# Masking the transposed probabilities for eight heads at once instead of four, with new instruction orders

### What does this kernel compute?

```python
q = apply_rope((x @ Wq) by heads); k = apply_rope(x @ Wk); v = x @ Wv
allowed = (i - j >= 0) & (i - j < 128)
attn = softmax(q k^T * hd**-0.5 + mask(allowed))
x = layernorm(x + (attn @ v) @ Wo + bo)
# weights of the MLP rounded to fp8; 512 -> 1536 -> 512
x = layernorm(x + (silu(x @ gate_w * gate_scale) * (x @ up_w * up_scale)) @ down_w * down_scale)
```

### What does the change do?

One PM step now masks two quarters (eight heads, 2048 columns) where it masked one (1024 columns), so a tile has two PM steps instead of four. It waits for the split of the second of its two quarters, and PW waits for two masks. The steps of all five engines are in new orders. In the diff the orders are cut to the first lines of FIRST and to parts of ORDER.

```diff
 FIRST = {
     "tensor": """
-        XT.0:0 XT.1:0 KV:0 Z.6:0 Q.0:0 Q.1:0 KX:0 Z.2:0 SC:0 KB:0 KT:0 S.0.0:0 S.0.1:0 S.0.2:0 PT.0.0:0 S.0.3:0
+        Z.1:0 XT.0:0 XT.1:0 Q.0:0 SC:0 Z.4:0 Q.1:0 KV:0 KX:0 KB:0 Z.5:0 KT:0 S.0.0:0 S.0.1:0 S.0.2:0 PT.0.0:0 S.0.3:0
...
 ORDER = {
     "tensor": """
-        U.7:3 WO.0:2 G.8:3 KB:1 KT:1 PT.1.0:2 DN.4:3 U.8:3 PT.1.1:2 DN.5:3 G.9:3 PT.1.2:2 DN.6:3 U.9:3 PT.1.3:2 G.10:3
-        U.10:3 PV.1:2 PW.1:2 S.0.0:1 G.11:3 WO.1:2 S.0.1:1 U.11:3 DN.7:3 X1T.0:2 DN.8:3 S.0.2:1 DN.9:3 X1T.1:2 DN.10:3
...
-        U.4:2 PT.0.1:1 XT.1:0 DN.1:2 G.5:2 S.1.2:1 U.5:2 DN.2:2 PT.0.2:1 KV:0 S.1.3:1 G.6:2 U.6:2 PT.0.3:1 Q.0:0 KX:0
-        Q.1:0 PV.0:1 DN.3:2 PW.0:1 G.7:2
+        U.7:3 WO.0:2 DN.3:3 PT.1.0:2 G.8:3 U.8:3 PT.1.1:2 DN.4:3 G.9:3 PT.1.2:2 DN.5:3 U.9:3 PT.1.3:2 DN.6:3 G.10:3
+        KB:1 U.10:3 PV.1:2 KT:1 PW.1:2 G.11:3 S.0.0:1 WO.1:2 S.0.1:1 DN.7:3 U.11:3 X1T.0:2 DN.8:3 S.0.2:1 DN.9:3
...
+        XT.1:0 S.1.1:1 G.4:2 U.4:2 PT.0.1:1 KV:0 S.1.2:1 DN.1:2 DN.2:2 PT.0.2:1 KX:0 S.1.3:1 G.5:2 U.5:2 G.6:2 U.6:2
+        PT.0.3:1 Q.0:0 PV.0:1 Q.1:0 PW.0:1 G.7:2
...
     "vector": """
...
-        A2.4:2 S.1.2:1 YN.1:3 PT.0.2:1 S.1.3:1 PM.0.0:1 VL:1 PM.0.1:1 PM.0.2:1 PT.0.3:1 PM.0.3:1 KV:0 Q.0:0 A1.5:2
-        R.1.1:1 A1.6:2 A2.5:2 Q.1:0 R.1.2:1 O3.0:1 A2.6:2 KH:0 LN1.0:1 A1.7:2 LNS.0:1 PT.1.0:1 A2.7:2 PM.1.0:1
-        PT.1.1:1 A1.8:2 PM.1.1:1 R.1.3:1 A2.8:2 PT.1.2:1 VB:0 PM.1.2:1 PT.1.3:1 A1.9:2 PM.1.3:1
...
+        YS.1:3 A2.4:2 PT.0.2:1 S.1.3:1 YN.1:3 KV:0 PT.0.3:1 PM.0.0:1 A1.5:2 R.1.0:1 R.1.1:1 PM.0.1:1 R.1.2:1 Q.0:0
+        A2.5:2 A1.6:2 Q.1:0 O3.0:1 A1.7:2 KH:0 A2.6:2 LN1.0:1 R.1.3:1 PT.1.0:1 A2.7:2 LNS.0:1 PT.1.1:1 A1.8:2 A2.8:2
+        PT.1.2:1 PM.1.0:1 PT.1.3:1 PM.1.1:1 A1.9:2 A2.9:2
...
-        pt_masked = signal("pt_masked", 8)
+        pt_masked = signal("pt_masked", 4)
...
-                        wait(pe, pt_masked, g, 4 * a + 4)
+                        wait(pe, pt_masked, g, 2 * a + 2)
...
                 elif what == "PM":
                     a, r = args
-                    wait(dve, pt_split, g, 4 * a + r + 1)
-                    nc.vector.tensor_tensor(ptc[:, r, :, :, :].rearrange("p u h n -> p (u h) n"),
-                                            pt[:, r, :, :, :].rearrange("p u h n -> p (u h) n"),
-                                            seen_h[:].unsqueeze(1).broadcast_to([P, 2 * HQ, P]),
+                    wait(dve, pt_split, g, 4 * a + 2 * r + 2)
+                    two = slice(2 * r, 2 * r + 2)
+                    nc.vector.tensor_tensor(ptc[:, two, :, :, :].rearrange("p r u h n -> p (r u h) n"),
+                                            pt[:, two, :, :, :].rearrange("p r u h n -> p (r u h) n"),
+                                            seen_h[:].unsqueeze(1).broadcast_to([P, 4 * HQ, P]),
                                             ALU.mult).then_inc(pt_masked[0], 1)
```

More of the change, by code:

```diff
@@ L94 @@
-        Q.0:2 Q.1:2 DN.3:0 U.6:0 PV.0:1 PW.0:1 G.7:0
+        Z.1:0 XT.0:0 XT.1:0 Q.0:0 SC:0 Z.4:0 Q.1:0 KV:0 KX:0 KB:0 Z.5:0 KT:0 S.0.0:0 S.0.1:0 S.0.2:0 PT.0.0:0 S.0.3:0
+        S.1.0:0 XT.0:1 S.1.1:0 PT.0.1:0 S.1.2:0 XT.1:1 PT.0.2:0 KV:1 S.1.3:0 KX:1 PT.0.3:0 Q.0:1 Q.1:1 PV.0:0 PW.0:0
+        WO.0:0 PT.1.0:0 Z.2:0 KB:1 PT.1.1:0 PT.1.2:0 PT.1.3:0 PV.1:0 KT:1 PW.1:0 S.0.0:1 WO.1:0 X1T.0:0 S.0.1:1
+        X1T.1:0 Z.6:0 XT.0:2 G.0:0 S.0.2:1 U.0:0 S.0.3:1 G.1:0 U.1:0 S.1.0:1 G.2:0 U.2:0 PT.0.0:1 XT.1:2 S.1.1:1 G.3:0
@@ L95 @@
+        U.3:0 G.4:0 U.4:0 S.1.2:1 G.5:0 KV:2 DN.0:0 PT.0.1:1 U.5:0 S.1.3:1 G.6:0 U.6:0 PT.0.2:1 DN.1:0 DN.2:0 KX:2
+        PT.0.3:1 Q.0:2 Q.1:2 PV.0:1 PW.0:1 G.7:0
     """,
     "scalar": """
-        SW.0:0 XT.0:0 SW.1:0 SW.2:0 XT.1:0 SW.3:0 W.0:0 KE:0 W.1:0 QH.0:0 W.2:0 QH.1:0 SW.4:0 W.3:0 KV:0 KH:0 KT:0
-        W.4:0 W.5:0 W.6:0 S.0.0:0 S.0.1:0 E.0.0:0 W.7:0 S.0.2:0 E.0.1:0 PT.0.0:0 S.0.3:0 E.0.2:0 PT.0.1:0 S.1.0:0 VH:0
-        W.8:0 S.1.1:0 XT.0:1 W.9:0 W.10:0 E.0.3:0 S.1.2:0 W.11:0 XT.1:1 E.1.0:0 PT.0.2:0 S.1.3:0 W.12:0 KE:1 E.1.1:0
@@ L100 @@
[L100 to L104, removed]
@@ L105 @@
-        QH.0:2 B.5:0 A1.7:0 E.1.3:1 KV:2 W.33:0 KT:2 PT.1.0:1 W.34:0 B.6:0 A1.8:0 PT.1.1:1 B.7:0 PT.1.2:1 PT.1.3:1
-        W.35:0 A1.9:0 A1.10:0 O2.1:1 S.0.0:2 B.8:0 B.9:0 S.0.1:2 E.0.0:2
+        XT.0:0 SW.0:0 XT.1:0 SW.1:0 SW.2:0 SW.3:0 W.0:0 W.1:0 W.2:0 W.3:0 QH.0:0 W.4:0 KE:0 QH.1:0 KH:0 W.5:0 W.6:0
+        SW.4:0 W.7:0 KV:0 KT:0 VH:0 W.8:0 S.0.0:0 S.0.1:0 E.0.0:0 S.0.2:0 E.0.1:0 S.0.3:0 E.0.2:0 PT.0.0:0 S.1.0:0
+        E.0.3:0 S.1.1:0 W.9:0 PT.0.1:0 XT.0:1 E.1.0:0 XT.1:1 S.1.2:0 PT.0.2:0 W.10:0 W.11:0 KE:1 S.1.3:0 W.12:0
@@ new lines @@
+        E.1.1:0 PT.0.3:0 W.13:0 W.14:0 QH.1:1 QH.0:1 O2.0:0 W.15:0 KH:1 W.16:0 KV:1 E.1.2:0 E.1.3:0 W.17:0 PT.1.0:0
+        PT.1.1:0 W.18:0 PT.1.2:0 PT.1.3:0 W.19:0 W.20:0 KT:1 O2.1:0 W.21:0 S.0.0:1 E.0.0:1 X1T.0:0 W.22:0 X1T.1:0
+        S.0.1:1 S.0.2:1 W.23:0 XT.0:2 A1.0:0 S.0.3:1 E.0.1:1 A1.1:0 W.24:0 S.1.0:1 E.0.2:1 B.0:0 A1.2:0 W.25:0 B.1:0
+        S.1.1:1 XT.1:2 PT.0.0:1 B.2:0 A1.3:0 W.26:0 E.0.3:1 A1.4:0 E.1.0:1 S.1.2:1 W.27:0 KE:2 VH:1 PT.0.1:1 B.3:0
+        S.1.3:1 W.28:0 A1.5:0 PT.0.2:1 PT.0.3:1 W.29:0 E.1.1:1 B.4:0 W.30:0 W.31:0 W.32:0 E.1.2:1 A1.6:0 QH.1:2 O2.0:1
@@ L107 @@
+        E.1.3:1 KH:2 B.5:0 QH.0:2 PT.1.0:1 KV:2 A1.7:0 B.6:0 A1.8:0 W.33:0 PT.1.1:1 B.7:0 PT.1.2:1 B.8:0 W.34:0 A1.9:0
+        PT.1.3:1 W.35:0 A1.10:0 KT:2 O2.1:1 S.0.0:2 B.9:0 VH:2
     """,
     "vector": """
-        XT.0:0 SW.0:0 XT.1:0 SW.1:0 SW.2:0 WE.0:0 SW.3:0 WE.1:0 WA.0:0 Q.0:0 WE.2:0 Q.1:0 WE.3:0 KV:0 KH:0 WA.1:0 IN:0
-        VB:0 WA.2:0 WE.4:0 WA.3:0 WE.5:0 SW.4:0 WA.4:0 WE.6:0 WE.7:0 WA.5:0 S.0.0:0 S.0.1:0 R.0.0:0 WA.6:0 S.0.2:0
-        R.0.1:0 WA.7:0 PT.0.0:0 S.0.3:0 PM.0.0:0 PT.0.1:0 S.1.0:0 WE.8:0 WE.9:0 PM.0.1:0 S.1.1:0 WE.10:0 WA.8:0
@@ L112 @@
[L112 to L121, removed]
@@ L122 @@
-        R.1.3:1 PM.1.1:1 WE.34:0 WE.35:0 A1.8:0 PT.1.2:1 A2.8:0 WA.33:0 PM.1.2:1 PT.1.3:1 VB:2 WA.34:0 PM.1.3:1 A1.9:0
-        WA.35:0
+        SW.0:0 XT.0:0 SW.1:0 XT.1:0 SW.2:0 WE.0:0 WE.1:0 Q.0:0 WA.0:0 WA.1:0 WE.2:0 SW.3:0 Q.1:0 WE.3:0 WE.4:0 WA.2:0
+        WA.3:0 KV:0 WE.5:0 WA.4:0 IN:0 WA.5:0 WE.6:0 SW.4:0 WE.7:0 KH:0 WE.8:0 WA.6:0 VB:0 S.0.0:0 S.0.1:0 R.0.0:0
+        S.0.2:0 WA.7:0 R.0.1:0 S.0.3:0 WE.9:0 R.0.2:0 PT.0.0:0 S.1.0:0 R.0.3:0 WA.8:0 S.1.1:0 XT.0:1 WA.9:0 WE.10:0
+        PT.0.1:0 XT.1:1 S.1.2:0 PT.0.2:0 WA.10:0 VL:0 S.1.3:0 PM.0.0:0 WE.11:0 KV:1 WE.12:0 WE.13:0 WA.11:0 PT.0.3:0
@@ new lines @@
+        WE.14:0 Q.0:1 PM.0.1:0 R.1.0:0 WA.12:0 R.1.1:0 WA.13:0 O3.0:0 WE.15:0 KH:1 WA.14:0 WE.16:0 WA.15:0 LN1.0:0
+        R.1.2:0 Q.1:1 R.1.3:0 PT.1.0:0 WE.17:0 WA.16:0 WA.17:0 PT.1.1:0 PT.1.2:0 PM.1.0:0 WE.18:0 PT.1.3:0 WE.19:0
+        PM.1.1:0 WA.18:0 VB:1 WE.20:0 WA.19:0 O3.1:0 LNS.0:0 WE.21:0 LN2.0:0 WE.22:0 S.0.0:1 LN1.1:0 LNS.1:0 R.0.0:1
+        X1T.0:0 LN2.1:0 WA.20:0 WA.21:0 X1T.1:0 WA.22:0 S.0.1:1 WE.23:0 WE.24:0 S.0.2:1 A1.0:0 XT.0:2 A2.0:0 S.0.3:1
+        A1.1:0 WE.25:0 WA.23:0 S.1.0:1 A2.1:0 A1.2:0 WA.24:0 R.0.1:1 A2.2:0 WE.26:0 R.0.2:1 S.1.1:1 A1.3:0 A2.3:0
@@ new lines @@
+        PT.0.0:1 XT.1:2 WE.27:0 R.0.3:1 WA.25:0 WA.26:0 A1.4:0 S.1.2:1 A2.4:0 WE.28:0 PT.0.1:1 VL:1 WE.29:0 WA.27:0
+        S.1.3:1 A1.5:0 PT.0.2:1 PM.0.0:1 WA.28:0 WE.30:0 PT.0.3:1 WA.29:0 KV:2 A2.5:0 R.1.0:1 PM.0.1:1 R.1.1:1 Q.0:2
+        WE.31:0 WA.30:0 O3.0:1 WE.32:0 A1.6:0 WA.31:0 A2.6:0 R.1.2:1 LN1.0:1 Q.1:2 LNS.0:1 PT.1.0:1 KH:2 R.1.3:1
+        A1.7:0 WA.32:0 WE.33:0 A2.7:0 A1.8:0 PT.1.1:1 WA.33:0 WE.34:0 A2.8:0 PT.1.2:1 PM.1.0:1 A1.9:0 WE.35:0 A2.9:0
+        PT.1.3:1 PM.1.1:1 WA.34:0 WA.35:0
@@ L124 @@
     """,
     "gpsimd": """
[L126 to L130, removed]
@@ L131 @@
-        B.11:0 N.0.0:2 B.0:1 YS.0:0 N.0.1:2 B.1:1 N.0.2:2 N.0.3:2 B.2:1 KV:2 YS.1:0
+        QA:0 QH:0 W.0:0 W.1:0 W.2:0 KV:0 W.3:0 W.4:0 W.5:0 W.6:0 N.0.0:0 N.0.1:0 N.0.2:0 W.7:0 N.0.3:0 XB.0:0 W.8:0
+        W.9:0 W.10:0 QA:1 W.11:0 W.12:0 QH:1 N.1.0:0 W.13:0 W.14:0 N.1.1:0 XB.1:0 W.15:0 N.1.2:0 W.16:0 KV:1 N.1.3:0
+        W.17:0 W.18:0 W.19:0 LNS.0:0 LNS.1:0 W.20:0 W.21:0 W.22:0 XB.0:1 N.0.0:1 B.0:0 B.1:0 W.23:0 XB.1:1 W.24:0
+        B.2:0 N.0.1:1 W.25:0 W.26:0 N.0.2:1 W.27:0 B.3:0 N.0.3:1 W.28:0 N.1.0:1 W.29:0 W.30:0 B.4:0 QA:2 N.1.1:1 QH:2
@@ L132 @@
+        B.5:0 N.1.2:1 LNS.0:1 W.31:0 W.32:0 N.1.3:1 B.6:0 B.7:0 KV:2 W.33:0 W.34:0 B.8:0 B.9:0 W.35:0 LNS.1:1 B.10:0
+        B.11:0 N.0.0:2 N.0.1:2 B.0:1 N.0.2:2 B.1:1 YS.0:0
     """,
     "sync": """
-        C.0:0 C.1:0 C.3:0 C.5:0 C.2:0 C.7:0 C.6:0 L.3:0 QP.0:0 QP.1:0 C.4:0 QS:0 C.9:0 C.10:0 C.8:0 LD:1 C.11:0 C.12:0
-        LR:0 C.16:0 L.4:0 C.13:0 C.17:0 C.14:0 C.18:0 C.15:0 LD:2 C.22:0 C.21:0 C.20:0 C.19:0 QP.0:1 C.23:0 QP.1:1
-        C.25:0 QS:1 C.24:0 C.26:0 C.27:0 C.28:0 LD:0 C.30:0 C.32:0 C.29:0 C.31:0 LR:1 C.33:0 C.34:0 C.35:0
+        C.1:0 C.4:0 LD:0 C.0:0 C.5:0 C.6:0 C.3:0 C.2:0 L.4:0 C.8:0 L.3:0 QP.0:0 QP.1:0 C.7:0 QS:0 C.9:0 LD:1 C.11:0
@@ L137 @@
```

(66 more changed lines are left out.)

61 lines of the change are left out of this document (33 added, 28 removed).

### What does the profiler show before the change?

How to read it: one execution, slowest core, us unless ns; L and a number is a source line. 1 busy time by engine, 2 the same in 40 slices (tenths; PEclk the granted TensorE clock), 3 DMA queues, 4 the chain that set the end, 5 groups by cost and what they waited for, 6 DMA issues and landing times.

```text
span 1023.1 us, 21247 instructions
## 1 busy us (share of the span) xinstructions
PE 953.9 (93%) x7289; PEld 782.5 (76%) x7289; DVE 828.2 (81%) x1704; ACT 623.0 (61%) x1953; POOL 453.0 (44%) x592
## 2 busy tenths in 40 slices
...
GB/s 204 243 122 211 98 80 95 54 150 43 162 2 165 40 109 95 48 157 43 163 1 159 46 104 101 42 163 40 165 2 151 54 126 79 43 124 1 43 1 41
DMA packets 80155, 96.36 MB, mean 94 GB/s; under 512 B 9240, under 2 KB 60848, under 8 KB 75952
## 3 DMA queue, kind: packets, MB, share of 16 engines
...
...
## 4 chain that ended last, share of the span: by engine, by line
PE 83%; DVE 6%; ACT 3%; issue 3%; DMA 2%; POOL 1%; SPq 0%; ACTq 0%; DVEq 0%; POOLq 0%
PE down L815 16%; PE gu L801 16%; PE gu L802 15%; PE pair L726 6%; PE turned L739 5%; PE turned L767 4%; PE turned L635 3%; PE turned L636 3%; PE turned L637 3%; PE pair L699 2%; PE pair L701 2%; PE pair L700 2%; PE turned L655 1%; PE turned L787 1%; DVE ptc L1070 1%
## 5 line engine op out<-in xcount | busy, mean ns | idle before, releaser
L1203 POOL TENSOR_TENSOR hid_lo<-mlp_tmp,hid_hi 128x256 fp32r<-128x256 f32 x192 | 141.6, 740 | 223.8 <-ACT hid_hi L930 223.4
L897 ACT ACTIVATE prob<-prob,top 128x128 f32<-128x128 f32 x512 | 198.2, 392 | 23.0 <-DVE top L1053 23.0
L801 PE MATMUL gu<-x1t_hi,gate_q 128*128 128x256 f16 x768 | 180.7, 276 | 0.9 <-DVE mlp_tmp L1118 0.4
L801 PE MATMUL gu<-x1t_hi,up_q 128*128 128x256 f16 x768 | 179.5, 274 | 0.0
L802 PE MATMUL gu<-x1t_lo,gate_q 128*128 128x256 f16 x768 | 179.2, 274 | 0.0
L802 PE MATMUL gu<-x1t_lo,up_q 128*128 128x256 f16 x768 | 178.8, 273 | 0.0
L1194 POOL TENSOR_TENSOR prob<-prob,recip 128x512 f32<-128x512 f32 x128 | 142.3, 1113 | 73.4 <-DVE recip L1058 73.0
L815 PE MATMUL down<-down_q,hid_hi 128*128 128x512 f32 x384 | 164.1, 427 | 0.1
L815 PE MATMUL down<-down_q,hid_lo 128*128 128x512 f32 x384 | 150.9, 393 | 0.0
L904 ACT ACTIVATE pt<-turned 128x512 f16<-128x512 f32 x128 | 76.0, 593 | 83.7 <-PE turned L739 83.5
L924 ACT ACTIVATE mlp_tmp<-gu,half_g 128x256 f32<-128x256 f32 x192 | 89.7, 468 | 61.0 <-PE gu L802 60.9
(11 more groups left out here) (120 smaller groups left out, 2155.5 us busy)
## 6 DMA issues: line engine op xcount, KB each, us to landing
...
```

What stands on the lines that cost most here:

```text
L801: nc.tensor.matmul(gu[:, i % 2, u, :], w[:, i, c, :], x1t_hi[:, c, :], start=(c == 0), stop=False)
L897: last = nc.scalar.activation(prob_of[a][:, h, :], prob_of[a][:, h, :], ACT.Exp, bias=top[:, h:h + 1], accum_out=total_of[a][:, h:h + 1])
L1203: nc.gpsimd.tensor_tensor(hid_lo[:, i % HID, :], hid_t[:, i % 2, :], hid_hi[:, i % HID, :].bitcast(F32), ALU.subtract).then_inc(hid_split[ ...
```

### How long did it take before?

| | before |
|---|---|
| median of 3 runs | 1024.12 us (1022.63 to 1026.78) |
| profiled execution | 1024.84 us |
| its span in the profile | 1023.1 us |
| mean granted TensorE clock | 0.969 of full speed |
| TensorE (PE) busy | 953.9 us, 93% |
| VectorE (DVE) busy | 828.2 us, 81% |
| ScalarE (ACT) busy | 623.0 us, 61% |
| GpSimd (POOL) busy | 453.0 us, 44% |

### What happened to the run time?

The edit cost 1.3% of the run time.

| | before | after |
|---|---|---|
| median | 1024.55 us (4 runs) | 1037.74 us (4 runs, 1037.14 to 1038.49) |
| ratio to before | 1 | 1.0131, 95% interval 1.0117 to 1.0144 |
| profiled execution, its span | 1024.84, 1023.1 us | 1038.49, 1036.7 us |
| mean granted TensorE clock | 0.969 | 0.968 |
| PE, DVE busy | 953.9, 828.2 us | 958.0, 833.0 us |

The changed kernel is 13.2 us slower.

A forecast was written before the change was run, and what follows sets the result against it. The prediction took TensorE to bound the kernel where the masks run (busy 735.89 of 740 us). From 1024.1 us it took 2 for mask waits, 1.6 for the start and 0.5 for the end: 1020 us, between 1011 and 1029.

The forecast's parts named there:

- a gain of 1.6 us: At the start: first query product ahead, warm-up transposes moved off the chain, queries' way through memory begins 1.6 us earlier.
- the warm-up transposes move to where TensorE only waits for input: At the start: eight warm-up transposes, 1.58 us on the chain, move to the front; part of the 1.6 us.
- VectorE's saved time is not the kernel's: Mask pairs on VectorE: one instruction costs under 1.37 us, but VectorE is not the limit, so little is time.
- The 2 us to come back from waits for masks: On TensorE: it waits for masks 5 times, 4.0 us in all; about half, 2 us, comes back.
- the new orders hide the longer mask behind other products: Each tile's last mask, up to 0.68 us longer, is hidden by a query product or key transpose between value products.
- the reordered end: At the kernel's end: the new order gives 0.5 us.
- The way named to the slower side: Longer last mask exposed in half of 32 tiles, 11 us, time 1035 us; slower by over 0.5% had chance 0.17.

### Why was the prediction wrong?

The main cause: the new order of VectorE's first steps puts the split of the second half of the query weights behind the eviction of the first query product (VectorE's reading of it). The second query product then waits 6.5 us for it and, after the wait, runs at a granted clock of 0.50 and takes 5.28 us; with the split early it took 2.91 us at 1.00. The key and value product stands behind it on TensorE and is as late, and so are the first scores, at 51.71 instead of 38.79 us. With only that step moved forward again, the profiled span fell from 1036.7 to 1027.3 us, and the kernel from 1.31% to 0.29% above the one before. With TensorE's first steps put back as well it was 0.10% above.

- The prediction gave the start a gain of 1.6 us, since the first query product now stood ahead of the key and value product and of eight warm-up transposes. This step failed: the start lost 12.2 us. The prediction had read TensorE's order alone. What the first query product waits for is VectorE's split weights, so leading TensorE's list did not help it: it started at 19.73 us, 1.5 us later than before. The change had rearranged VectorE's list as well, and the costly step stands there.
- It said that the warm-up transposes move to where TensorE only waits for input. They need the identity, which is also what the input's transposes wait for. The identity landed at 8.80 us, the warm-up transposes ran first, and the input's began 1.76 us later. The first query product also ran its products 0.21 us apart, not 0.12, up to 24.4 us. That its new place did this is not shown: with the merged mask alone, whose first steps are the old ones, they were 0.21 us apart up to 20.4 us too. Putting the transposes and the key and value product back was worth about 0.2% (from 0.29% to 0.10% above the kernel before, with intervals that just overlap).
- It said that VectorE's saved time is not the kernel's, as TensorE is full. This held: a pair of masks fell from 1.366 to 1.215 us, and a group went from 57.75 to 57.81 us. The Trainium skill, VectorE: DVE Perf Modes, section "The perf-mode tier table (the rule you actually need)", gives 1224 ns for a two-input operation (tensor_tensor) on 2048 bf16 elements in SBUF. The 1.215 us of the merged mask, on 2048 fp16 elements, agree.
- The 2 us to come back from waits for masks were mis-sized. TensorE's waits for masks fell from 4.0 to 1.1 us, but a group did not get shorter (57.75 and 57.81 us).
- It said that the new orders hide the longer mask behind other products. This held, and it was needed: with the old orders and the merged mask the kernel took 1031.37 us beside 1025.7, 0.61 us more per group, and with the new orders the mask adds nothing that can be measured (a ratio to the kernel before of 1.0131 with it, 1.0130 without).
- It gave the reordered end a gain of 0.5 us; by one profile of each kernel the end lost about 0.7 us, less than the runs of one kernel differ.
- The way named to the slower side, 1035 us by a mask exposed in half of the tiles, came close to the measured 1037.74 us by luck. Its mechanism showed only under the old orders, where it cost 5.7 us, and not under those that the change has.
